# A gated-linear-attention and mixture-of-experts block on one core: three record scatters under way, pair 0's values spread by matmuls, and a new order of the passage

**Trace summary.** One profiled execution on the slowest core, in us unless ns is written; L12 is line 12 of the kernel. 1 busy time (PEld: TensorE's weight loads), 2 busy tenths in 40 slices (PEclk: granted clock), 3 DMA queues, 4 the chain that ended last, 5 costly groups with the idle time before them and its releaser, 6 DMA issues. The chain is left out here.

```text
span 470.9 us, 10480 instructions
## 1 busy us (share of the span) xinstructions
PE 421.5 (90%) x2778; PEld 338.9 (72%) x2778; DVE 367.0 (78%) x1207; ACT 341.5 (73%) x976; POOL 324.5 (69%) x298
## 2 busy tenths in 40 slices
PE   5958999999989999899999998489995999999993
PEld 3425666666666666577877878388995999999993
DVE  4378999999989889744887788688774677787874
ACT  2558688888888887697689877575872677777772
POOL 1137699999998999746226665645777877777775
PEclk9979999999999999999998999579998899999998
DMA  6476555656565645070001116346572986677620
GB/s 164 122 180 150 134 135 135 145 146 152 141 153 128 147 118 128 0 222 3 2 13 47 42 47 214 91 121 181 167 231 66 268 239 193 192 200 199 197 68 20
DMA packets 44666, 62.40 MB, mean 133 GB/s; under 512 B 6702, under 2 KB 30129, under 8 KB 42560
## 3 DMA queue, kind: packets, MB, share of 16 engines
q1 hardware_dynamic: 40000, 52.92, 44.1%
q0 software_dynamic: 4320, 8.47, 5.0%
q10 hardware_dynamic: 288, 0.34, 0.3%
HBM read 48.45 MB, written 13.71 MB: 132 GB/s over the span
## 5 line engine op out<-in xcount | busy, mean ns | idle before, releaser
L583 POOL DMA_INDIRECT expert_regions<-row_buffers,row_i x64 | 61.6, 963 | 55.5 <-DMA expert_regions<-row_buffers,row_i 22.4
L928 POOL DMA_INDIRECT out_rows<-h2t x71 | 70.6, 995 | 32.3 <-issue 26.4
L747 PE MATMUL bank<-ew,h2t 128*128 x568 | 80.9, 286 | 4.0 <-DVE h2t L879 3.2
L731 PE MATMUL bank<-h2t,slab 128*128 128x128 f32 x568 | 79.7, 285 | 0.5 <-ACT h2t L765 0.5
L2043 POOL TENSOR_TENSOR states<-states,queries 128x1024 f32<-128x1024 f32 x32 | 75.0, 2365 | 5.0 <-DVE states L1786 5.0
L747 PEld LDWEIGHTS bank<-ew,h2t 128*128 128x128 f32 x568 | 70.4, 195 | 8.4 <-issue 6.4
L1786 DVE TENSOR_TENSOR_SCAN states<-bank,kv 128x512 f32<-128x512 f32 x64 | 72.9, 1203 | 0.5 <-issue 0.4
L731 PEld LDWEIGHTS bank<-h2t,slab 128*128 128x128 f32 x568 | 72.0, 199 | 1.4 <-issue 0.7
L1063 PE MATMUL bank<-states,con 128*128 128x256 f32 x256 | 60.4, 381 | 0.2 <-POOL states L2043 0.2
L1063 PEld LDWEIGHTS bank<-states,con 128*128 128x128 f32 x256 | 47.4, 190 | 7.2 <-POOL states L2043 1.1
L1029 PE MATMUL bank<-ht,wc 128*64 128x256 f32 x320 | 45.2, 412 | 6.0 <-DVE kv L1777 4.5
(11 more groups left out here) (201 smaller groups left out, 881.5 us busy)
## 6 DMA issues: line engine op xcount, KB each, us to landing
slab<-in_slabs SPq DMA_DIRECT2D x71, 258.0 KB
kv<-values_by_head SPq DMA_DIRECT2D x32, 512.0 KB, 6.4
h2t<-expert_regions SPq DMA_DIRECT2D x71, 65.0 KB
x_sb<-in_x SPq DMA_DIRECT2D x32, 128.0 KB, 6.1
values_by_head<-row_buffers SPq DMA_DIRECT2D x16, 256.0 KB, 2.1
out_rows<-h2t POOLq DMA_INDIRECT x71
expert_regions<-row_buffers,row_i POOLq DMA_INDIRECT x64, 2.4
expert_regions<-pad_record SPq DMA_DIRECT2D x9, 65.0 KB, 4.9
```

The lines of the kernel that those rows point to most:

```text
L583: pool.indirect_dma_start(out=regions, out_offset=bass.IndirectOffsetOnAxis(ap=row_i[:, q, g:g + 1].bitcast(U32), axis=0), in_=rec[:, ring ...
L731: ins = pe.matmul(to[:, at:at + P], slab[:, item % SLABS_C, c * P:(c + 1) * P], c_xwt[:, s, :], start=True, stop=True)
L747: ins = pe.matmul(bank[7][:, 0:D], c_ht[:, s, c * P:(c + 1) * P], ew2[:, bass.ds(e * HC + c * D, D)], start=(c == 0), stop=(c == HC - 1 an ...
L928: pool.indirect_dma_start(out=out, out_offset=bass.IndirectOffsetOnAxis(ap=rc[:, q, D + 1:REC].bitcast(U32), axis=0), in_=c_y[:, item % RO ...
```

**Old kernel.**

| | us |
|---|---|
| median of the runs (470.70 to 471.92) | 471.61 |
| the profiled execution | 472.68 |
| its span, first to last instruction | 470.9 |
| PE busy | 421.5 (90%) |
| DVE busy | 367.0 (78%) |
| ACT busy | 341.5 (73%) |
| POOL busy | 324.5 (69%) |

**Computes.**

```python
x = L0_attn_x                                    # (32, 256, 128): 32 sequences of 256 tokens
x = layernorm(x + attn(x)); x = layernorm(x + ffn(x))
# attn:
h = ln(x); q, k, v = h @ Wq, h @ Wk, h @ Wv      # 16 heads, DK 4, DV 8
gk = log_sigmoid(h @ gk_w1 @ gk_w2 + gk_b2) / 16
def step(S, inp):                                # over the 256 tokens
    S = exp(gt)[..., None] * S + kt[..., None] * vt[..., None, :]
    return (S, einsum('bhk,bhkv->bhv', qt, S))
o = rms(gla(q * DK ** -0.5, k, v, gk), rms_w) * (g * sigmoid(g)); x = x + o @ Wo
x = x + gelu(ln(x) @ W1 + b1) @ W2 + b2
# ffn: top 2 of 8 experts are marked, each token keeps the output of its last marked expert
for i in range(8):
    wi = wf[:, i:i + 1]
    y = relu(xf * wi @ w1[i] + b1[i]) @ w2[i] + b2[i]
    out = where(wi > 0, y, out)
```

**Patch.** Three edits.

**Scatters.** `UNDER_WAY = 3` semaphores serve all batches; scatter n (counted over all batches) waits for scatter n-3. The last batch is again not paced. `all_scattered` counts accordingly.

**Pair 0's values.** A constant of 128x512 (`C_REP`, 256 KB) is loaded by SP ahead of Wo (`copiers`). PE's `replicate_v(piece)` multiplies `vt` of pair 0 by these 0/1 selecting matrices into PSUM, four pieces of four matmuls, and DVE's `first_keys` (keys plus bias, 128x256) and four `outer_piece` (128x512 each) take the place of `outer_product(0)`. SP no longer writes or reads `v_dram` for pair 0 and issues `replicate_v` from k = 3 on.

**Order.** Steps 0 to 3 of the loop of phase A are written out on all engines, and the passage is written in a new order on PE, ACT, DVE and POOL.

```diff
+        UNDER_WAY = 3
+        PACED = 4 * BATCHES[-2][1]
-                    if g >= TURNS[q] > 1:
-                        pool.wait_ge(scattered[q][g % 2], 16 * (g // 2))
+                    n = 4 * BATCHES[q][0] + g
+                    if n < PACED:
+                        need(pool, scattered[n % UNDER_WAY], 16 * (n // UNDER_WAY))
+            def replicate_v(piece):
+                pe.wait_ge(v_sb, 1)
...
+                for b in range(2):
+                    for j in range(2):
+                        ins = pe.matmul(bank[COPY_BANKS[piece]][b * KD:(b + 1) * KD, j * T:(j + 1) * T],
+                                        copiers[:, 2 * piece + j, :], vt[:, 0, b * T:(b + 1) * T], start=True, stop=True)
+                ins.then_inc(copied, 1)
+            def first_keys():
+                dve.wait_ge(k_done, 1)
+                dve.tensor_scalar(o_rs[:, :], bank[1][:, 0:T], bias[:, B_K:B_K + 1], None, ALU.add).then_inc(multiplied, 1)
+            def outer_piece(piece):
...
+                dve.wait_ge(copied, piece + 1)
+                ins = dve.tensor_tensor(kv[:, 0, :].rearrange("p (v t) -> p v t", v=DV)[:, rows, :],
+                                        o_rs[:, :].unsqueeze(1).to_broadcast([P, 2, T]),
+                                        bank[COPY_BANKS[piece]][:, :].rearrange("p (v t) -> p v t", v=2), ALU.mult)
# PE, start (transposes of pair 1 go to bank 5)
+            transpose_x(0)
+            bias_products()
+            transpose_x(1)
+            project_v(0)
+            project_zq(0)
+            project_g(0)
+            project_v(1)
+            project_k(0)
+            replicate_v(0)
...
+            replicate_v(3)
+            project_zq(1)
# ACT, start
+            rstd_first(0)
+            copy_wz()
+            rstd_first(1)
+            evacuate_ht(0)
+            evacuate_ht(1)
+            evacuate_v(0)
+            evacuate_v(1)
+            evacuate_q(0)
# DVE, start
+            stats_first(0)
+            var_first(0)
+            stats_first(1)
+            var_first(1)
+            scale_rest()
+            copy_projections()
+            first_keys()
...
+            scan(0)
+            stats_first(3)
+            var_first(3)
+            log_sigmoid(1)
+            copy_ffn()
# PE, passage
             turn(0)
             hidden(0)
+            turn(1)
             prefix(4)
-            turn(1)
...
             hidden(22)
+            turn(24)
             back(21)
             hidden(23)
-            turn(24)
             back(22)
# ACT, passage
             take_turned(0)
-            weigh(1)
             norm_rows(3, 8, 12)
             rstd(5)
-            norm_rows(4, 0, 4)
-            exps(5)
+            weigh(1)
             take_turned(1)
             weigh(2)
+            exps(5)
             relu(0)
# DVE, passage
-            slot_table(1, 2)
             rows_out(6)
             relu(8)
-            norm_out(4)
+            slot_table(1, 2)
             rows_out(7)
# POOL, passage
+            scatter(5, 6, 7)
+            store(7)
+            store(8)
+            scatter(5, 7, 8)
             store(9)
             store(10)
             store(11)
             store(12)
-            scatter(5, 7, 8)
             store(13)
```

More of the change, by code:

```diff
@@ L83, in constants @@
     c[:, C_128:C_128 + NTILE] = P * np.arange(NTILE)[None]
+    col = np.arange(KD)
+    for v in range(DV):
+        c[:, C_REP + v * KD:C_REP + (v + 1) * KD] = (r[:, None] // DV == col[None] // DK) & (r[:, None] % DV == v)
     return c
@@ L1024, in project_v @@
                     pe.wait_ge(wcv_ready, 1)
+                elif i == 1:
+                    pe.wait_ge(v_sb, 1)
                 pe.matmul(bank[0][:, :], wc[:, W_V:W_V + D], ht[:, i % 2, :], start=True, stop=True).then_inc(v_done, 1)
+            def replicate_v(piece):
+                pe.wait_ge(v_sb, 1)
+                if piece == 0:
+                    pe.wait_ge(wo_ld, 32)
+                elif piece == 1:
+                    pe.wait_ge(wc_ready, 1)
+                elif piece == 2:
+                    pe.wait_ge(ht_done, 2)
+                else:
+                    pe.wait_ge(multiplied, 2)
+                for b in range(2):
+                    for j in range(2):
+                        ins = pe.matmul(bank[COPY_BANKS[piece]][b * KD:(b + 1) * KD, j * T:(j + 1) * T],
+                                        copiers[:, 2 * piece + j, :], vt[:, 0, b * T:(b + 1) * T], start=True, stop=True)
+                ins.then_inc(copied, 1)
             def by_batch(to, col, w, i):
@@ L1105, in _ @@
             hidden, turn, back, expert_step = phase_c_pe(pe)
[L1107 removed]
+            transpose_x(0)
[7 more added lines that the diff above has]
+            replicate_v(0)
+            replicate_v(1)
+            replicate_v(2)
+            replicate_v(3)
+            project_zq(1)
+            transpose_x(2)
+            project_g(1)
+            project_v(2)
+            project_g(2)
+            fold_ffn()
+            project_zq(2)
+            project_k(1)
+            sum_keys(0, 0)
+            sum_keys(0, 1)
+            transpose_x(3)
+            sum_squares(0)
+            project_v(3)
+            project_k(2)
+            project_g(3)
+            project_zq(3)
+            output_product(0)
+            for k in range(4, PAIRS):
                 def on(s):
                     return k >= s
[L1111 to L1114 removed]
+                sum_keys(k - 3, 0)
                 if on(5):
                     transpose_second(k - 5)
[L1117 to L1137 removed]
+                sum_keys(k - 3, 1)
+                project_k(k - 1)
+                transpose_x(k)
+                sum_squares(k - 3)
+                project_v(k)
+                project_zq(k)
+                project_g(k)
+                output_product(k - 3)
             sum_keys(13, 0)
             sum_keys(13, 1)
+            transpose_second(11)
             project_k(15)
@@ L1337, in evacuate_ht @@
                 need(act, k_done, i - 1)
-                act.activation(ht[:, i % 2, :], bank[0][:, :], ACT.Copy).then_inc(ht_done, 1)
+                act.activation(ht[:, i % 2, :], bank[5 if i == 1 else 0][:, :], ACT.Copy).then_inc(ht_done, 1)
             def evacuate_v(i):
@@ L1425, in _ @@
             take_turned, relu, rstd_out, weigh, expert_step = phase_c_act(act)
-            for k in range(PAIRS):
+            rstd_first(0)
[6 more added lines that the diff above has]
+            evacuate_q(0)
+            z_abs_of(0)
+            z_exp_of(0)
+            z_log_of(0)
+            sig_exp_of(0)
+            gate_sum(0)
+            rstd_first(2)
+            sig_log_of(0)
@@ L1428, in on @@
+            decay_of(0)
+            z_abs_of(1)
+            evacuate_ht(2)
+            sig_of(0)
+            gate_sum(1)
+            evacuate_q(1)
+            z_exp_of(1)
+            sig_exp_of(1)
+            sig_log_of(1)
+            z_log_of(1)
+            evacuate_v(2)
+            sig_of(1)
+            z_abs_of(2)
+            rstd_first(3)
+            decay_of(1)
+            gate_sum(2)
+            z_exp_of(2)
+            for k in range(4, PAIRS):
                 def on(s):
@@ L1588, in _ @@
             weigh(3)
+            relu(1)
+            take_turned(3)
+            norm_rows(4, 0, 4)
+            weigh(4)
             norm_rows(4, 4, 8)
-            norm_rows(4, 8, 12)
+            relu(2)
             rstd_out(0)
-            relu(1)
-            relu(2)
-            take_turned(3)
-            weigh(4)
             take_turned(4)
@@ L1911, in _ @@
             rows_of(9)
-            shift_of(2)
-            choice_of(2, 3)
-            rows_of(10)
-            stats_of(8)
-            places_of(2)
-            slot_table(0, 0)
-            slot_table(0, 1)
+            choice_of(2, 3)
+            places_of(2)
+            stats_of(8)
+            rows_of(10)
+            slot_table(0, 0)
+            shift_of(2)
             stats_of(9)
```

602 lines of the change are left out of this document (293 added, 309 removed).

**After the run.** New time over old: 0.9603, so faster.

The changed kernel takes 452.17 us (median of 4 runs, 451.1 to 453.74) where the kernel before takes 471.15 (469.8 to 471.92): a ratio of 0.9603, 95% interval 0.9563 to 0.9643, 19.0 us less by the medians. The forecast was 456.1, with a range of 449.5 to 464. The profiled execution took 453.74 us, with a span of 452.0.

A forecast was written before the change was run, and what follows sets the result against it. PE bounds almost everywhere from 199 us, except at the handover and before turn 24; POOL and DVE pace phase A. 3.3 + 4.2 + 8.0 = 15.5 us, taking the median from 471.6 to 456.1, range 449.5 to 464.

The forecast's parts named there:

- Start: Phase A: pair 0's scan begins at 25.3 instead of 28.3, and all of phase A moves by 3.3 us (0 to 5).
- The better side of the range: In pair 0's start: with `project_zq` at the high clock, 1.7 us better than the 3.0 us forecast for the scan.
- The feared wait for the selectors: On DVE, `scale_rest` waits for loads ahead of `copy_projections`, moving that from 10.44 to 13 to 13.5; up to 1.5 us.
- Handover: Passage to the experts: DVE is next once records are on time; slot 6's product at 320.7 instead of 324.89, 4.2 us.
- Late records: Turn 24 on PE: the wait for slot 24's records and the low clock behind it go, 8.0 us.
- 14 us of landing waits go, 8 before scatter 32: On POOL, a third scatter under way removes about 14 us of about 20 us of waits, 8 before scatter 32.
- The four stores help: On POOL, four stores fewer stand before the last scatter, 5.1 us, so slot 24's records come sooner.
- 5 us to spare: At turn 24: slot 24's records are in and weighed at 348, and PE's turn comes at 353.
- The rival that a landing is a stall of the whole queue: POOL's scatters: a third lands no sooner; only start and four stores help, 8.4 us, 463.2; chance 0.12.
- Passage: Stretch from 199 to 295 us: same work in a new order, 0 us taken, from -3 to +3.
- likeliest case: Whole kernel: the forecast of 453 to 459 us, chance 0.45.
- the rival that gave 450 to 452: Passage: PE's 6 us of idle and low clock halve, and the handover runs at the high clock; chance 0.18.

**Why the prediction was right.**

It named what bounded the kernel, and all three terms of the sum have the right sign and place. Two of them also have the right size, one of these in part by luck. Of 18.9 us between the two profiled executions the trace splits 18.3 up to the product of slot 70: 5.4 us at scatter 1, 4.15 more at slot 6, 7.9 more at slot 24 and 0.8 behind it.

**Start: 3.3 forecast, 5.4 measured, the mis-sized term.** The mechanism was right: DVE starts the scan when the decay is there, and `kv` is ready before it. Timelines of PE, ACT and DVE:

```profile
13.93 2.60 PE L1066 MATMUL bank<-ht,wc 128*64 128x256 f32 x16
...
18.00 3.70 PE L1060 MATMUL bank<-row_buffers,h2t 128*64 128x256 f32 x32
```

```profile
14.04 0.69 ACT L1407 ACTIVATE row_buffers<-bank,bias 128x512 f32<-128x512 f32 x1 [1.11 <-PE bank L1046]
...
22.43 0.67 ACT L1434 ACTIVATE bank<-z_log,bz 128x510 f32<-128x510 f32 x1
```

```profile
20.77 1.87 DVE L1862 TENSOR_TENSOR kv<-o_rs,bank 128x512 f32<-128x512 f32 x3
23.20 4.57 DVE L1881 TENSOR_TENSOR_SCAN states<-bank,kv 128x512 f32<-128x512 f32 x4 [0.56 <-ACT bank L1434]
```

`evacuate_v(0)` came at 14.04, not 15.2; `project_zq(0)` and `project_g(0)` took 2.60 us, not the 3.68 of the earlier trace rows. The trace's first record of a granted clock, at its full level, is at 15.28 us, within them, and from there on they go at twice the pace; in the kernel before it is at 17.70, when they were nearly done. (The windows print 1.00 for the time ahead of that record too.) In the new order PE does not stand still from 8.6 us on, where it stood 0.69 us before `project_v(0)` in the kernel before; whether that brings the full clock sooner is not shown. The pieces began at 18.0, not 20, and took 0.93 us each, a little less than the lower of the forecast's two prices (0.98). So `kv` was ready at 22.64 (24.7 forecast), the decay began at 22.43, the scan at 23.20 (25.3) and `apply_q` of pair 1 at 38.74 (40.3). The better side of the range, 1.7 us, had been counted for `project_zq` at the high clock; 2.1 came. The feared wait for the selectors did not show: the copies on DVE began at 11.66, earlier than the 13 to 13.5 expected, and what read them stood behind PE anyway. That the gain travels through phase A holds: 5.1 us at the first scan, 5.2 at `apply_q` of pair 1, 5.4 at pair 13, 5.4 at scatter 1. With x taken out of the comparison the start gave 4.3 us by medians. So what was mis-sized is PE's way to the pieces: `evacuate_v(0)` came 1.2 us sooner than counted, and the products behind it, taken at the low clock of the earlier trace rows, were 1.1 us shorter.

**Handover: 4.2 forecast, 4.15 measured.** The forecast said that DVE, not PE, is next, with 28.6 us of work from its last sum of rows (L478) to the product of slot 6. That sum ends at 286.89 and the product begins at 315.38, 28.5 us, in which DVE's timeline shows two idle times, of 0.31 and 0.18 us; it is busy for 25.1 us, and the rest are gaps too short to be listed between 111 operations. In the kernel before, DVE stood 2.83 us for PE in the same stretch. Halving PE's time at the low clock changed the way to slot 6 by 0.4 us, which fits the forecast. That the number is so near is partly luck: with the 5.4 us of phase A taken out, the last sum ended at 292.3, not 291.1, and the way from there took 28.5, not 29.6, and the two errors cancel. Neither part owns the 4.2 us. With the old start, three scatters under way give 2.8 us (81.98 to 79.17) and the new order another 1.6; but beside the start and the new order the two kernels with two under way took 77.54 and 80.38, against the changed kernel's 77.83, so there the third scatter gave between nothing and 2.6 us. How the order gives its part is shown only as far as the windows go (one stretch of low clock less); how much of it is DVE's new list was not tested.

**Late records: 8.0 forecast, 7.9 measured.** No idle before turn 24, no low clock behind it. Of the step "14 us of landing waits go, 8 before scatter 32" the second half was close, 8.8 us between scatters 1 and 32 (50.48 to 41.71). The first was too small, 19.8 us went, and 4.3 us of new waits for row numbers came in return, as POOL now outruns DVE. The last scatter went out at 337.8, not 342.6, since `norm_rows(5, 4, 8)` was done at 330.7, well before the 336 of the forecast; scatters alone took the wait at turn 24 away, with the stores where they were. "The four stores help" was a reason without effect: with them in their old place the trace stays as it is. The forecast's 5 us to spare was tested up to 4.8 us and held.

**Landings.** The rival that a landing is a stall of the whole queue, so that a third scatter brings nothing, is refuted by scatters alone, 9.3 us by medians. By the Trainium skill's page "DMA: Bandwidth & Descriptors", section "Anatomy of one DMA — SWDGE (gpsimd) path", a scatter of this size would take 2.15 us, an estimate from its figures, and the third would be worth nothing, as the prediction worked out. The runs disagree (0.9819, interval 0.9776 to 0.9863), because the landings spread from 2.3 to 5.0 us.

**Passage: 0 forecast.** PE is busy for 90.1 of the 96 us to 295, just over the 90 below which the prediction would have called itself wrong; the last five of these us now belong to the handover. Alone the new order did nothing for the time (1.0040, 1.0003 to 1.0077). What it gives, in part booked by the forecast under the handover, appears only in company, as 0.003 to 0.004 within the intervals and as 3.3 us in the traces.

**The sum** came out 3.4 us short in the profiled executions: 2.1 from the start, 0.8 behind slot 24, the rest behind slot 70. The median moved by 19.0 us. The median lies just under the likeliest case's 453 to 459, at the edge of the rival that gave 450 to 452 for a better passage and a handover at the high clock; it got there by a larger start, and not by what that rival names.

**What to carry to other kernels.**

Ask of a wait for DMAs in flight what the *spread* of the landings is, not the median: one more under way took 20 of 22 us of landing waits away, and the stage took 41.7 to 42.7 us in every kernel that had it. What it uncovers is the next producer, here the row numbers of DVE. Count everything that an engine queues behind such a wait, and all its later readers (here the records of slot 0, those of slot 24 and the additions of bias rows): removing one of them only shows the next. And size a part of a change in the company it will have: the same start gave 12.4 us alone and 4.3 with the loads of x out of the way.

**What the runs showed of the hardware.**

A load of 128 KB that is issued right behind a broadcast of 1 MB on the same queue lands 6.1 us after its issue (median; up to 7.6 in the changed kernel), about as long as each half of the broadcast takes (median 6.4). In phase A it is DVE's wait: the kernel before gained 4.6 us (0.9879, interval 0.9842 to 0.9916) by issuing x one pair earlier, an edit that has nothing to do with this change. The changed kernel did not gain by it.

Indirect scatters of 65 KB land 2.3 to 5.5 us after issue in these kernels, whether two or three are under way. The median is 2.3 to 2.6 us in the kernels with two and 2.4 to 3.1 in those with three, and the longest 4.0 to 5.5 and 4.5 to 5.4.

Filling PE's idle time with products keeps the granted clock up where they stand, but it falls again behind the next gap without them (PE busy 0.73 of 2 us from 292 to 294, granted clock 0.50 from 296 to 298). The time at the low clock was moved and halved, from 6.8 us to 3.4, and not removed.

The windows print a granted clock of 1.00 for the first microseconds of all these kernels, but the trace holds no record of it until 15.28 us (17.70 in the kernel before). In the kernel before, 16 products that take 1.95 us at 22.02 take 3.68 at 14.14. For the start, read the clock from the pace of the products.

Behind an idle of 2.5 to 2.8 us of PE at the end of phase A, four products of 512 columns took 1.95 us in the profile of the changed kernel and 3.35 to 3.54 in those of three kernels made from it, where the granted clock fell to 0.50 there. Two of the three have the same lists up to that place, so the fall comes in some executions and not in others.
